# Graph network kernel, third part: order of VectorE's small work in a step, and eight weight places for the last 20 expert tiles

## The chip, the cores and the metric

One core of one Trainium2 chip. The metric is the device time of the whole program in microseconds (us), a median over several executions. The profile is of one further execution, taken by the hardware profiler.

## The reference

For N = 6250 nodes with D = 256 features and 206250 edges, four residual layers follow one another:

1. x += sum over edges of (LN(x) @ W[rel])[src] * w1, a relational graph layer with 16 relations;
2. x += a feed-forward layer on the half of the nodes with the largest router weights;
3. x += leaky(add @ W1.T + b1) + leaky(mul @ W2.T + b2), where side = the edge-weighted sum of LN(x) over the 100000 pairs' edges and the loops, add = h + side and mul = h * side;
4. x += a mixture of 8 experts, top 2 of 8 by gate, each expert relu(x @ ew1 + eb1) @ ew2 + eb2 with 512 hidden columns, the two results weighted by a softmax of the two gate logits.

Everything is float32. The "third part" of the kernel holds layers 3 and 4.

## The kernel before

The nodes are cut into BLOCKS = 49 blocks of 128. Every engine runs its own list of instructions, and semaphores alone order the engines against each other. Parts one and two (until about 3265 us) are untouched by the change.

**The third part as a pipeline of steps** (`step1(tile, node, pair)`, laid out by `all_steps1`, L389). In one step the engines work on three things: the side sums of block `tile`; the dense work, gates and slots of block `node` = tile - 1; and, from step 7 on, a pair of expert tiles (`pair`). There are 49 steps with a tile, and one more, the last, with node 48 and pair 42 only. A step has eight sub-steps, e = 0 to 7:

- *Side sums.* VectorE makes one-hot matrices (`side_onehots`, L1337: one wide compare and three or four plus three narrow ones per chunk) into ONEHOT_BUFS = 4 places of the arena. TensorE multiplies them (L2003), ScalarE copies the result out (L1698), and TensorE multiplies the result with the resident rows (L2017) and the one-hots with 24 fetched row blocks (L2029). GpSimd fetches those 24 row blocks of the next tile by indirect DMAs (L699), whose indices VectorE writes in two halves (`row_numbers`, L1373). At the end of the step VectorE takes the sum (`take_side`, L1385), and TensorE's next L2029 waits for that. The list AHEAD (L52) says which chunk's one-hots VectorE makes in which sub-step: chunk e + 3 in each, except that those of e = 2 stand in e = 3.
- *Node work.* e = 0: sum and product with the side sum (L1221, L1223), for which TensorE has transposed the rows; e = 2: the two dense results are added up and the statistics of the norm taken (L1231 to L926); e = 3: the normed block `h` is written (L937), and TensorE transposes it at e = 4 (L1783 `ps_t<-ident,h`); e = 5 and 6: the gate's 17 small operations.
- *Slots.* After the loop over e, TensorE's `count_picks` (L1981) counts how many lanes each expert gets. VectorE's `hand_over` (L1287) makes each lane's two slots from it, at e = 0 of the next step; GpSimd's `sort_rows` (L675) scatters `h` to those slots of sorted_d, behind the first three fetches of that step. `list_tiles` (L1489, 19 small instructions) lists the expert tiles that have become full; it stands at e = 2, between the statistics and the writing of `h`. `first_part` (L1312) adds the experts' bias part, and ScalarE stores the block to `out`.
- *Expert tiles.* A tile is 128 sorted rows of one expert. SyncE loads the rows (L508), 512 KB of first weights (L510) and 512 KB of second weights (L513) into two places each. TensorE transposes the rows, makes the hidden values (L2072, 16 instructions) and the output (L2080, 8 instructions); VectorE copies bias (L1453) and gate (L1461, L1462) and scales the output (`take_result`, L1469); GpSimd adds it to `out` with an indirect accumulating DMA (L688), one at a time.

**The end.** TILES = 106; tiles 0 to 85 ride in the steps (IN_LOOP = 86), 20 are left. VectorE lists the unfull tiles (`list_ends`) and makes node numbers for the lanes that pad them (`fill_rows`, L1540), for which TensorE gives one small product; GpSimd writes 8 pads to sorted_d (L725). Tiles 86 and 87 are loaded behind `list_ends`, tiles 88 to 105 behind the pads. In `load_tile` (L502) the second weights of tile j wait for the output of tile j - 2, and since SyncE takes its DMAs in order, the rows of tile j + 1 wait behind that. TensorE's order for tile j is: transposes of j, hidden values of j - 1, output of j - 2 (L2112).

Of the kernel before, what the change touches and what calls it, by code (L numbers as in the profile page):

```python
# [5 lines left out]
ALU = mybir.AluOpType  # L6
# [6 lines left out]
P = 128  # L13
# [38 lines left out]
AHEAD = ((3,), (4,), (), (5, 6), (7,), (8,), (9,), (10,))  # L52
# [12 lines left out]
LIST_STEPS, END_STEPS, PAD_STEPS = 17, 3, 8  # L65
assert max(n for _, n in CHUNKS) <= CHUNK and GATHERED == NCH * FETCH and NCH % ONEHOT_BUFS == 0
# [5 lines left out]
def gnn_kernel(nc, x, edge_ints, dst_lanes, src_lanes, norm0, norm1_lanes, wrel, wr, br, w1, b1, w2, b2,  # L72
# [9 lines left out]
    with ctx:  # L82
# [169 lines left out]
        far_all = stage3_arena(BLOCKS * GATHERED).rearrange("p (i b) -> p i b", b=GATHERED)  # L252
# [26 lines left out]
        wt2 = [v[:, KD * EHID:2 * KD * EHID].rearrange("p (c n) -> p c n", c=EC) for v in wt]  # L279
        pads = stage4(EXPERTS * ROW).rearrange("p (e c) -> p e c", c=ROW)  # L280
# [126 lines left out]

        def end_tiles(eng, tile):

            for j in range(IN_LOOP, IN_LOOP + 2):  # L410
                tile(j, j % 2, j // 2)
            with eng.Fori(IN_LOOP // 2 + 1, TILES // 2) as m:
                for q in range(2):
                    tile(2 * m + q, q, m)
# [15 lines left out]
        def _(sp):  # L430
# [144 lines left out]
            sp.wait_ge(r_tiles, 2 * BLOCKS + 2)  # L575
            sp.wait_ge(r_out, 32 * BLOCKS)
            hold(sp)
            for q in range(2):
                load_tile(IN_LOOP + q, q)
            sp.wait_ge(r_out, 32 * BLOCKS + 16 * EXPERTS)  # L580
            hold(sp)
            with sp.Fori(IN_LOOP // 2 + 1, TILES // 2) as m:  # L582
                for q in range(2):
                    load_tile(2 * m + q, q)
# [5 lines left out]
        def _(pool):  # L590
# [130 lines left out]
            add_result(IN_LOOP - 1, 1)  # L721
            pool.wait_ge(r_pads, 2)
# [4 lines left out]
            pool.wait_ge(r_first, 16 * BLOCKS)  # L727

            def tile(j, q, times):
                add_result(j, q)  # L730

            end_tiles(pool, tile)


        @block.vector
        def _(dve):
# [627 lines left out]
            def all_row_numbers():  # L1364
# [3 lines left out]
                then(dve.tensor_copy(far_all, far_lane))  # L1368
                then(dve.scalar_tensor_tensor(
                    out=far_all, in0=block_base[:, 0:GATHERED].unsqueeze(1).broadcast_to([P, BLOCKS, GATHERED]),  # L1370
                    scalar=float(P // BUCKET_STRIDE), in1=far_all, op0=ALU.mult, op1=ALU.add))
# [47 lines left out]
            def step1(tile, node, pair):  # L1419
                prev, prev_pair = earlier(node), earlier(pair)  # L1420
# [153 lines left out]
            def end_tile(j, q, times):  # L1574
                tile_bias(j, q)
                take_result(j - 2, q, END_BANKS)
                tile_gate(j, q, times)
# [11 lines left out]
            for c in range(ONEHOT_BUFS - 1):  # L1589
                side_onehots(0, c)  # L1590
            then(dve.memset(blank, 0.0))
# [9 lines left out]
            hand_over(BLOCKS - 1, IN_LOOP // 2 - 1)  # L1601
            first_part(BLOCKS - 1)
# [4 lines left out]
            for q in range(2):  # L1607
                tile_bias(IN_LOOP + q, q)
                if q == 0:
                    fill_rows()  # L1610
# [602 lines left out]
```

## Time and profile before

| | us |
|---|---|
| median of 3 runs | 5709.28 (5704.43 to 5715.72) |
| time of the profiled execution | 5688.81 |
| its span | 5687.0 |
| TensorE matmuls busy | 4853.6 (85%) |
| TensorE weight loads busy | 4207.3 (74%) |
| VectorE busy | 3465.0 (61%) |
| GpSimd busy | 3096.3 (54%) |
| ScalarE busy | 972.7 (17%) |

Time runs along the engines' instructions; "idle before" is the time in which an engine had nothing running just before an instruction, with what released it. The granted clock is TensorE's clock as a share of 2.4 GHz.

### The profile page before, as it was taken

What the parts mean: (1) busy time and instruction counts of PE and PEld (TensorE: products, weight loads), DVE (VectorE), ACT (ScalarE), POOL (GpSimd) and SP (SyncE); (2) the same over time, 40 slices, a digit from 0 to 9 for tenths busy, and PEclk for the clock granted to TensorE, in tenths of its full rate; (3) what the DMA queues carried; (4) which work ended last, traced back from release to release, by engine and by line L of the source; (5) the groups of instructions that cost most, each with busy time, mean ns of one, the idle gap of its engine ahead of it and who ended that gap; (6) DMA issues with size and microseconds to landing.
All of it is one profiled execution on the core that took longest, in us unless ns stands there. A gap on an engine that the chain in (4) does not pass through costs nothing. (4 is left out here: it accounts for less than half of the span.)

```text
span 5687.0 us, 104090 instructions
## 1 busy us (share of the span) xinstructions
PE 4853.6 (85%) x33120; PEld 4207.3 (74%) x33120; DVE 3465.0 (61%) x11432; ACT 972.7 (17%) x2154; POOL 3096.3 (54%) x3023
## 2 busy tenths in 40 slices
PE   6888886898999999999998179999999999999944
PEld 2333334888888888888887179999998999999934
DVE  3222224676667766766764678777777777777620
ACT  1111110111111111111111012222222222222211
POOL 0000004777777777777774077666666666666411
PEclk9999997999889998999998589999999999999967
DMA  3333333333333333333333334554554545554434
GB/s 151 125 125 129 133 129 123 106 106 107 106 106 105 107 105 106 106 107 105 106 106 92 119 106 120 151 142 142 147 153 142 144 142 147 151 142 142 139 94 107
DMA packets 376983, 699.83 MB, mean 123 GB/s; under 512 B 103400, under 2 KB 249584, under 8 KB 370128
## 3 DMA queue, kind: packets, MB, share of 16 engines
q0 software_dynamic: 154416, 394.55, 25.3%
q1 hardware_dynamic: 201328, 188.78, 10.9%
q10 hardware_dynamic: 21168, 115.61, 5.2%
q8 instruction: 37, 0.61, 0.0%
q14 instruction: 34, 0.28, 0.0%
HBM read 536.78 MB, written 156.86 MB: 122 GB/s over the span
## 5 line engine op out<-in xcount | busy, mean ns | idle before, releaser
L629 POOL DMA_INDIRECT ring<-table,idx x1617 | 1661.3, 1027 | 1347.2 <-DVE idx L866 856.2
L699 POOL DMA_INDIRECT arena<-table,far_idx x1176 | 1149.5, 977 | 867.7 <-DVE far_idx L1377 521.5
L1831 PE MATMUL ps_seg<-onehot,ring 128*128 128x64 f32 x6468 | 854.9, 299 | 103.7 <-DMA ring<-table,idx 103.4
L1831 PEld LDWEIGHTS ps_seg<-onehot,ring 128*128 128x128 f32 x6468 | 849.2, 216 | 109.7 <-issue 62.3
L2029 PE MATMUL ps_y<-arena 128*128 128x128 f32 x4704 | 621.7, 285 | 18.6 <-DMA arena<-table,far_idx 14.3
L2017 PE MATMUL ps_y<-ring,acc 128*128 128x128 f32 x4900 | 612.0, 275 | 0.0
L2029 PEld LDWEIGHTS ps_y<-arena 128*128 128x128 f32 x4704 | 588.5, 201 | 21.8 <-DMA arena<-table,far_idx 15.0
L2017 PEld LDWEIGHTS ps_y<-ring,acc 128*128 128x128 f32 x4900 | 580.0, 192 | 0.0
L1798 PE MATMUL ps_seg<-arena,hT 128*128 128x512 f32 x1176 | 541.1, 611 | 0.0
L1870 PEld LDWEIGHTS ps_y<-arena 128*128 128x128 f32 x3528 | 432.5, 198 | 101.6 <-DVE arena L992 85.5
L1870 PE MATMUL ps_y<-arena 128*128 128x102 f32 x3528 | 440.0, 281 | 62.2 <-DVE arena L992 62.0
L2003 PE MATMUL ps_seg<-arena 128*128 128x128 f32 x2646 | 392.4, 291 | 91.3 <-DVE arena L1350 91.3
L818 DVE COPY arena<-ps_seg 128x512 f32<-128x512 f32 x196 | 135.5, 691 | 533.3 <-PE ps_seg L1798 533.3
L2003 PEld LDWEIGHTS ps_seg<-arena 128*128 128x128 f32 x2646 | 353.8, 204 | 109.4 <-issue 107.0
L1798 PEld LDWEIGHTS ps_seg<-arena,hT 128*128 128x128 f32 x1176 | 228.8, 198 | 270.9 <-issue 270.9
L882 DVE TENSOR_SCALAR onehot<-iota_w,drel,ewt 128x64 f32<-128x64 f32 x1617 | 375.3, 333 | 13.5
L1345 DVE TENSOR_SCALAR arena<-iota_w,pair,pair_w 128x128 f32<-128x128 f32 x1323 | 379.0, 349 | 0.0
L1698 ACT ACTIVATE ring<-ps_seg 128x384 f32<-128x384 f32 (+1 forms) x392 | 209.2, 534 | 758.5 <-PE ps_seg L2003 758.3
L1350 DVE TENSOR_SCALAR arena<-iota_w,pair,pair_w 128x128 f32<-128x128 f32 x1176 | 335.5, 357 | 1.4 <-PE ps_y L2029 1.4
L688 POOL DMA_INDIRECT out_x<-w_sb x106 | 174.7, 1648 | 254.7 <-DVE w_sb L1469 203.3
L1783 PE MATMUL ps_t<-ident,h 128*128 128x128 f32 x294 | 74.8, 344 | 272.1 <-DVE h L810 144.7
L1671 ACT ACT_TABLE_LOAD x48 | 61.6, 1283 | 1414.6 <-DVE mv L926 1414.6
(315 smaller groups left out, 6508.8 us busy)
## 6 DMA issues: line engine op xcount, KB each, us to landing
table<-arena ACTq DMA_DIRECT2D x49, 2048.0 KB, 6.6
w_sb<-in_ew SPq DMA_DIRECT2D x106, 512.0 KB, 4.7
onehot<-in_ew SPq DMA_DIRECT2D x106, 512.0 KB
ring<-table,idx POOLq DMA_INDIRECT x1617
arena<-table,far_idx POOLq DMA_INDIRECT x1176
w_sb<-sorted_d SPq DMA_DIRECT2D x106, 132.5 KB, 3.6
xa<-in_x SPq DMA_DIRECT2D x49, 128.0 KB, 5.2
xb<-in_x SPq DMA_DIRECT2D x49, 128.0 KB
```

The source lines that it names most:

```text
L629: pool.indirect_dma_start(ring[:, s, t, :], None, table0, bass.IndirectOffsetOnAxis(ap=idx[:, s, t:t + 1], axis=0)).then_inc(l0["rows"][s] ...
L699: pool.indirect_dma_start(far_rows[:, n, :], None, table1, bass.IndirectOffsetOnAxis(ap=far_idx[:, n:n + 1], axis=0)).then_inc(x_rows[c // ...
L882: ins = dve.tensor_scalar(onehot[:, s, t, :], iota_w[:, 0:WIN], drel[:, s, t:t + 1], ewt[:, s, t:t + 1], ALU.is_equal, ALU.mult)
L1345: dve.tensor_scalar(side_src[buf][:, j, :], iota_w[:, :], pair[:, 1, b0 + j:b0 + j + 1], pair_w[:, b0 + j:b0 + j + 1], ALU.is_equal, ALU.mult)
L1350: ins = dve.tensor_scalar(far_to[buf][:, j, :], iota_w[:, :], pair[:, 1, b:b + 1], pair_w[:, b:b + 1], ALU.is_equal, ALU.mult)
L1698: act.activation(edge_sum[c % 2][:, 0:n * P], ps_edge[c % 2][:, 0:n * P], ACT.Copy).then_inc(e_out, 1)
L1798: ins = pe.matmul(t_banks[c % 4][:, :], hT[:, q, k * P:(k + 1) * P], wrel_sb[:, k, c * CH:(c + 1) * CH], start=(k == 0), stop=(k == KD - 1))
L1831: ins = pe.matmul(ps_sum[s][:, k * WIN:(k + 1) * WIN], ring[:, s, t, k * P:(k + 1) * P], onehot[:, s, t, :], start=(t == 0), stop=(t == TG ...
L1870: ins = pe.matmul(ps_tab[:, 0:2 * BUCKETS], at_rank[k % 2][:, t, :], fields[k % 2][:, t, :, :].rearrange("p a b -> p (a b)"), start=(k == ...
L2003: ins = pe.matmul(ps_edge[c % 2][:, j * P:(j + 1) * P], side_dst[c % ONEHOT_BUFS][:, j, :], side_src[c % ONEHOT_BUFS][:, j, :], start=True ...
L2017: ins = pe.matmul(ps_side[:, k * P:(k + 1) * P], rows, edge_sum[c % 2][:, j * P:(j + 1) * P], start=False, stop=(b == BUCKETS - 1), skip_g ...
L2029: ins = pe.matmul(ps_side[:, k * P:(k + 1) * P], far_rows[:, FETCH * c + j, k * P:(k + 1) * P], far_to[c % ONEHOT_BUFS][:, j, :], start=(c ...
```

## The change

It has two halves, in the steps and at the end.

In the steps: TensorE's `count_picks` moves from behind the loop over e into e = 7, ahead of the output of the pair's second tile and of the last side sum. VectorE's `hand_over` moves from e = 0 of the next step to the end of its own step, ahead of `take_side`. `list_tiles` moves from e = 2 to e = 3, behind the writing of `h` (in the last step to e = 1). The one-hots are always made LEAD = 3 chunks ahead, so chunk 5 moves from e = 3 to e = 2. The row numbers of the first half are made at e = 7 of the step before, those of the second half at e = 3 instead of 4; for this `far_all` has one more block, filled by a memset. GpSimd's `sort_rows` goes ahead of the step's first fetches.

At the end: the last 20 tiles' weights have eight places in the arena (free once the side sums are done); a tile's weights wait for the output of the tile eight back, and for the weights of the tile two back to have landed. Rows are loaded apart from weights: those of tiles 86 to 88 before the last block is sorted, of 89 and 90 behind it, of 91 and on behind the pads. VectorE handles tile 86 ahead of `list_tiles`, and tile 87 ahead of the pads; from tile 88 on, it takes the result of j - 1 (before: j - 2) ahead of bias and gate of j. TensorE finishes tiles 86 and 87 ahead of the pads' small product, and GpSimd adds tile 86 ahead of the pads. All of it is written out instead of looped.

```diff
-AHEAD = ((3,), (4,), (), (5, 6), (7,), (8,), (9,), (10,))
+LEAD = ONEHOT_BUFS - 1
+FULL_BY_LAST, FULL_AT_END, WEIGHT_BUFS = 2 * BLOCKS - 9, 2 * BLOCKS - 7, 8
-        far_all = stage3_arena(BLOCKS * GATHERED).rearrange("p (i b) -> p i b", b=GATHERED)
+        far_all = stage3_arena((BLOCKS + 1) * GATHERED).rearrange("p (i b) -> p i b", b=GATHERED)
+        end_wt = [arena[:, b * 2 * KD * EHID:(b + 1) * 2 * KD * EHID] for b in range(WEIGHT_BUFS)]
...
             load_pair(BLOCKS - 1, BLOCKS - 1 - FIRST_NODE)
-            sp.wait_ge(r_tiles, 2 * BLOCKS + 2)
+            def end_rows(j):
+                at_row = tile_register(sp, row_sp, 1, j, SPARE_ROW)
+                wait(sp, r_tr, j - 1)
+                wait(sp, r_gate, j - 1)
+                sp.dma_start(tok[j % 2], sorted_d[bass.ds(at_row, P), :]).then_inc(r_in[j % 2], 16)
+                hold(sp)
+            def end_weights(j):
+                buf = (j - IN_LOOP) % WEIGHT_BUFS
+                e = tile_register(sp, expert_sp, 0, j, EXPERTS - 1)
+                if j - WEIGHT_BUFS >= IN_LOOP:
+                    sp.wait_ge(r_y, j - WEIGHT_BUFS + 1)
+                sp.wait_ge(r_wt1[j % 2], 16 * (j // 2))
+                sp.wait_ge(r_wt2[j % 2], 16 * (j // 2))
...
+            sp.wait_ge(r_tiles, 2 * (BLOCKS - 1))
+            sp.wait_ge(r_out, 32 * (BLOCKS - 1))
+            sp.wait_ge(e_side, BLOCKS)
+            end_rows(IN_LOOP)
+            end_weights(IN_LOOP)
+            end_rows(IN_LOOP + 1)
+            for j in range(IN_LOOP + 1, FULL_BY_LAST):
+                end_weights(j)
+            for j in range(IN_LOOP + 2, FULL_BY_LAST):
+                end_rows(j)
+            sp.wait_ge(r_tiles, 2 * BLOCKS)
             sp.wait_ge(r_out, 32 * BLOCKS)
-            for q in range(2):
-                load_tile(IN_LOOP + q, q)
+            for j in range(FULL_BY_LAST, FULL_AT_END):
+                end_weights(j)
+                end_rows(j)
+            sp.wait_ge(r_tiles, 2 * BLOCKS + 2)
+            end_weights(FULL_AT_END)
             sp.wait_ge(r_out, 32 * BLOCKS + 16 * EXPERTS)
-            with sp.Fori(IN_LOOP // 2 + 1, TILES // 2) as m:
-                for q in range(2):
-                    load_tile(2 * m + q, q)
+            for j in range(FULL_AT_END, TILES):
+                end_rows(j)
+                if j + 1 < TILES:
+                    end_weights(j + 1)
...
@@ GpSimd, step1
+                    if c == 0 and prev is not None:
+                        sort_rows(prev)
                     if more:
                         fetch_rows(tile + 1, c)
-                    if c == 0 and prev is not None:
-                        sort_rows(prev)
@@ VectorE
+                then(dve.memset(far_all, 0.0))
@@ VectorE, step1
-                    if e == 0 and prev is not None:
-                        hand_over(prev, prev_pair)
...
-                    if e == 2 and prev is not None:
+                    if e == (1 if tile is None else 3) and prev is not None:
                         list_tiles(prev)
                     if tile is not None:
-                        for c in AHEAD[e]:
-                            side_ahead(tile, c)
-                    if more and e in (0, 4):
-                        row_numbers(tile + 1, e // 4)
+                        side_ahead(tile, e + LEAD)
+                    if more and e == 3:
+                        row_numbers(tile + 1, 1)
+                    if more and e == 7:
+                        row_numbers(tile + 2, 0)
                     if pair is not None:
                         tile_work(node, pair, e)
+                if node is not None:
+                    hand_over(node, pair)
                 if tile is not None:
                     take_side(tile)
@@ VectorE, the end
-            hand_over(BLOCKS - 1, IN_LOOP // 2 - 1)
             first_part(BLOCKS - 1)
+            end_tile(IN_LOOP)
             list_tiles(BLOCKS - 1)
             list_ends()
+            end_tile(IN_LOOP + 1)
+            end_result(IN_LOOP)
             dve.wait_ge(e_sum, NCH * BLOCKS)
             dve.memset(pads, 0.0).then_inc(r_blank, 1)
...
+            fill_rows()
+            for j in range(IN_LOOP + 2, TILES):
+                end_result(j - 1)
+                end_tile(j)
+            end_result(TILES - 1)
@@ TensorE, step1
+                    if e == 7 and node is not None:
+                        count_picks(node)
                     if pair is not None:
                         tile_work(node, pair, e)
-                if node is not None:
-                    count_picks(node)
                 if tile is not None:
                     sum_edges(tile, NCH - 1)
@@ TensorE, the end
+                end_turn(IN_LOOP)
+                end_turn(IN_LOOP + 1)
                 pe.wait_ge(d1["o0"], BLOCKS)
                 pe.wait_ge(r_relu, IN_LOOP)
+                end_hidden(IN_LOOP)
+                pe.wait_ge(r_res, IN_LOOP)
+                end_output(IN_LOOP)
+                end_hidden(IN_LOOP + 1)
+                end_output(IN_LOOP + 1)
                 pe.wait_ge(r_list, LIST_STEPS * BLOCKS + END_STEPS + PAD_STEPS)
...
+                end_turn(IN_LOOP + 2)
+                for j in range(IN_LOOP + 3, TILES):
+                    end_turn(j)
+                    end_hidden(j - 1)
+                    if j > IN_LOOP + 3:
+                        end_output(j - 2)
```

ScalarE's list follows the same order, without changed work.

## Rows read from the trace of the kernel before

**Rows 1.** The page, busy time of each engine over the span.

```profile
PE 4853.6 (85%) x33120; PEld 4207.3 (74%) x33120; DVE 3465.0 (61%) x11432; ACT 972.7 (17%) x2154; POOL 3096.3 (54%) x3023
```

**Rows 2.** TensorE by stretch: window: length, busy (count), granted clock, DMA share, GB/s.

```profile
3672.00:3716.00 44.00, 41.49 (x330) 0.96 0.50 146
5466.00:5660.00 194.00, 100.00 (x442) 0.75 0.43 113
```

**Rows 3.** Waits from 3600 to 5400 us: who for whom, us in total, times, longest.

```profile
POOL arena L699 <- DVE far_idx L1377: 293.1, 40, 7.9
DVE ring L1385 <- PE ps_y L2017: 261.0, 40, 6.7
PE ps_t L1783 <- DVE h L937: 99.8, 41, 2.5
```

**Rows 4.** Timeline of one step, 5314 to 5359 us: start, length, instruction [idle before].

```profile
5314.70 0.48 DVE L1385 SCALAR_TENSOR_TENSOR ring<-acc,general,ps_y 128x256 f32<-128x256 f32 x1 [6.67 <-PE ps_y L2017]
...
5317.57 0.16 DVE L1307 CAST slot_i<-slot_f 128x2 int32<-128x2 f32 x1
...
5321.78 1.03 PE L1968 MATMUL ps_seg<-gw_sb,base 128*128 128x256 f32 x4
...
5323.60 0.68 DVE L1231 TENSOR_TENSOR z<-ps_seg,gb_sb 128x512 f32<-128x512 f32 x1
...
5326.58 0.18 DVE L926 BATCH_NORM_AGGREGATE mv<-st 128x2 f32<-128x6 f32 x1
...
5332.38 0.47 DVE L937 TENSOR_SCALAR h<-xa,mv,rstd 128x256 f32<-128x256 f32 x1
...
5332.91 0.69 PE L1783 MATMUL ps_t<-ident,h 128*128 128x128 f32 x2 [2.52 <-DVE h L937]
...
5334.67 2.08 PE L2029 MATMUL ps_y<-arena 128*128 128x128 f32 x12
...
5359.13 0.48 DVE L1385 SCALAR_TENSOR_TENSOR ring<-acc,general,ps_y 128x256 f32<-128x256 f32 x1 [6.71 <-PE ps_y L2017]
```

**Rows 5.** Timeline, TensorE behind its wait for h, in an early and the last full step.

```profile
3382.27 0.69 PE L1783 MATMUL ps_t<-ident,h 128*128 128x128 f32 x2 [5.06 <-DVE h L937]
...
5376.08 0.44 PE L1783 MATMUL ps_t<-ident,h 128*128 128x128 f32 x2 [1.26 <-DVE h L937]
...
5377.02 1.50 PE L2029 MATMUL ps_y<-arena 128*128 128x128 f32 x12
```

**Rows 6.** Timeline of the last step and of the end, 5400 to 5660 us.

```profile
5400.80 0.48 DVE L1385 SCALAR_TENSOR_TENSOR ring<-acc,general,ps_y 128x256 f32<-128x256 f32 x1 [12.82 <-PE ps_y L2017]
...
5440.18 1.82 DVE L1606 MEMSET ring<- 128x2120 f32 x1 [0.51 <-DVE ends_i L1538]
...
5453.01 0.98 POOL L725 DMA_INDIRECT sorted_d<-ring,ends_i  x1 [15.31 <-DVE ring L1571]
...
5465.84 0.35 SPq L508 DMA_DIRECT2D w_sb<-sorted_d  x1
...
5468.10 0.66 PE L1783 MATMUL ps_t<-ident,w_sb 128*128 128x128 f32 x2 [16.83 <-DMA w_sb<-sorted_d]
...
5474.12 0.48 DVE L1469 TENSOR_SCALAR w_sb<-ps_y,w_sb 128x256 f32<-128x256 f32 x1 [19.36 <-PE ps_y L2080]
...
5475.56 0.35 SPq L508 DMA_DIRECT2D w_sb<-sorted_d  x1
...
5481.62 0.15 DVE L1461 COPY w_sb<-w_sb 128x1 f32 x1 [7.02 <-DMA out_x<-w_sb]
...
5482.27 0.17 DVE L1453 COPY w_sb<-eb_sb 128x4 f32 x1 [0.43 <-issue]
...
5659.05 0.35 SPq L508 DMA_DIRECT2D w_sb<-sorted_d  x1
```

**Rows 7.** DMA view, tile rows: first from 3560 to 5300 us, then from 5465 us.

```profile
w_sb<-sorted_d SPq DMA_DIRECT2D x78, 132.5 KB, 2.9
...
w_sb<-sorted_d SPq DMA_DIRECT2D x18, 132.5 KB, 3.8
```

More of the change, by code:

```diff
@@ L577, in _ @@
             hold(sp)
[L578 to L579 removed]
+            for j in range(FULL_BY_LAST, FULL_AT_END):
+                end_weights(j)
+                end_rows(j)
+            sp.wait_ge(r_tiles, 2 * BLOCKS + 2)
+            hold(sp)
+            end_weights(FULL_AT_END)
             sp.wait_ge(r_out, 32 * BLOCKS + 16 * EXPERTS)
             hold(sp)
[L582 to L584 removed]
+            for j in range(FULL_AT_END, TILES):
+                end_rows(j)
+                if j + 1 < TILES:
+                    end_weights(j + 1)
@@ L726, in _ @@
                                         pads[:, e, :], None).then_inc(r_out, 16)
[L727 to L732, printed above, removed]
+            for j in range(IN_LOOP + 1, TILES):
+                add_result(j, j % 2)
         @block.vector
@@ L1367, in all_row_numbers @@
                 then(dve.tensor_scalar(far_lane, far_lane, P.bit_length() - 1, None, ALU.logical_shift_right))
-                then(dve.tensor_copy(far_all, far_lane))
+                then(dve.memset(far_all, 0.0))
+                then(dve.tensor_copy(far_all[:, 0:BLOCKS, :], far_lane))
                 then(dve.scalar_tensor_tensor(
-                    out=far_all, in0=block_base[:, 0:GATHERED].unsqueeze(1).broadcast_to([P, BLOCKS, GATHERED]),
-                    scalar=float(P // BUCKET_STRIDE), in1=far_all, op0=ALU.mult, op1=ALU.add))
+                    out=far_all[:, 0:BLOCKS, :], in0=block_base[:, 0:GATHERED].unsqueeze(1).broadcast_to([P, BLOCKS, GATHERED]),
+                    scalar=float(P // BUCKET_STRIDE), in1=far_all[:, 0:BLOCKS, :], op0=ALU.mult, op1=ALU.add))
             def row_numbers(i, half):
@@ L1419, in step1 @@
             def step1(tile, node, pair):
-                prev, prev_pair = earlier(node), earlier(pair)
+                prev = earlier(node)
                 more = tile is not None and not (isinstance(tile, int) and tile == BLOCKS - 1)
                 for e in range(NCH):
-                    if e == 0 and prev is not None:
-                        hand_over(prev, prev_pair)
                     if e == 1 and prev is not None:
@@ L1572, in fill_rows, with end_tile, end_result @@
                                 ).then_inc(r_pads, 2)
[L1574 to L1577, printed above, removed]
+            def end_tile(j):
+                tile_bias(j, j % 2)
+                tile_gate(j, j % 2, j // 2)
+            def end_result(j):
+                take_result(j, j % 2, END_BANKS)
             dve.wait_ge(m_out[0], M_OUT * ((BATCHES + 1) // 2))
@@ L1588, in _ @@
             decode(0)
-            for c in range(ONEHOT_BUFS - 1):
+            for c in range(LEAD):
                 side_onehots(0, c)
+            row_numbers(1, 0)
             then(dve.memset(blank, 0.0))
@@ L1757, in tile_relu, with end_turned, end_relu @@
                 ins.then_inc(r_relu, 1)
-            def end_tile(j, q, times):
-                tokens_turned(j, q, END_BANKS)
-                if not (isinstance(j, int) and j == IN_LOOP):
-                    tile_relu(j - 1, 1 - q, END_BANKS)
+            def end_turned(j):
+                tokens_turned(j, j % 2, END_BANKS)
+            def end_relu(j):
+                tile_relu(j, j % 2, END_BANKS)
             block0(0)
@@ L2162, in _ @@
             pe.wait_ge(e_side, BLOCKS)
-            pe.wait_ge(r_slot, BLOCKS)
             all_results()
```

89 lines of the change are left out of this document (39 added, 50 removed).

## The prediction, made before the change was run

> **What bounds the kernel now.** I read the page first: TensorE's matmuls are busy 85% of the span, VectorE 61%, GpSimd 54% [rows 1]. Then I cut the span at the third part. In a steady step of it TensorE is busy 41.49 of 44 us at a granted clock of 0.96; at the end, from 5466 to 5660 us, only 100 of 194 us at 0.75 [rows 2]. So the steps are bound by TensorE with a small hole in each, and the end is bound by something else.
>
> The view of waits names the hole: TensorE waits for `h` 41 times, 99.8 us in all, 2.43 us each. VectorE itself waits 6.5 us per step for the last side sum, GpSimd 7.3 us per step for its indices [rows 3]. So neither is full; VectorE merely does its work in an order that brings `h` late. The timeline of a step shows that order, counted from the start of `take_side` at 5314.70: slots written until 3.0, statistics done at 12.1, then the tile list, `h` ready at 18.2. TensorE had been free since 15.7 [rows 4].
>
> The hole costs more than its length. Behind a wait of 2.52 us, TensorE's two transposes take 0.69 us and its 12 matmuls 2.08 us; behind a wait of 1.26 us they take 0.44 and 1.50 us [rows 4, 5]. After the longer wait the clock is granted at its lower level, 1.2 GHz, for some microseconds; after the shorter one it stays at 2.4 GHz. A full step measured from `take_side` to `take_side` shows the sum: 44.43 us with the long wait, 41.67 us with the short one (5359.13 to 5400.80) [rows 4, 6]. Of those 2.76 us, 1.26 is waiting, 1.5 is clock.
>
> The end: 17 tiles from 5465.84 to 5659.05, 11.37 us each [rows 6]. The chain of waits there goes output, issue of the second weights, rows of the next tile, transposes, hidden values, output. No weights in it are late; their order in SyncE's queue delays the rows.
>
> **The change, part by part.**
>
> *The hole in the step.* `hand_over` (from the end of `take_side`, 5315.18, to 5317.73: 2.6 us) and `list_tiles` (most of the 5.6 us between the end of L926 and the start of L937) no longer stand ahead of `h` [rows 4]. They don't simply subtract. The dense results are there at 8.1 (5322.81), and VectorE, which starts on them at 8.9 today, would be there earlier and wait; so the statistics end at 12.1 - 0.8 = 11.3. Behind them now stand the one-hots of chunk 5, four wide. Their price comes from the 5.9 us between the slots' end (5317.73) and L1231 (5323.60), which hold two chunks of three and three block-wide operations [rows 4]: at least 2.0 and at most 2.9 for a chunk; I take 2.5. With 0.8 for the bias copy, reciprocal and `h`, `h` is ready at 14.6, 1.1 us before TensorE asks for it at 15.7 [rows 4]. The hole closes, and with it the clock loss: 41.67 - 1.26 = 40.4 us per step.
>
> *What is late next.* VectorE's work per step stays the same. It has 6.5 us of waiting today [rows 3]; a step 4.0 us shorter leaves 2.5, of which about 2 goes into the new wait for the dense results. The slots are made while the last output and last side sum run, some 4 us, which covers their 2.6. GpSimd works 44.4 - 7.3 = 37.1 us per step [rows 3], under 40.4; the sorts ahead of the first fetch wait for slots that are now ready at the end of the step before. Both margins are thin, so I add 0.2 us: 40.6 us. **39 steps at 44.4 us become 39 x 3.8 = 148 us less.** The other ten: one with a wait of 5.06 us [rows 5], worth some 7, and nine with short waits of 1.3 to 1.6 us at full clock, worth 1.3 to 2.4 each as far as GpSimd allows; 20 us together.
>
> *The memset of `far_all`*, 1200 columns: 1.82 us for 2120 columns [rows 6] gives 1.0; TensorE waits for this stretch, so it counts in full. The other edits in the steps are moves and cost nothing while TensorE covers them: a slipped one-hot or index has several microseconds of cover, `take_side` none.
>
> *The end, before the pads.* Today the last step and the end take 5687.0 - 5400.8 = 286.2 us; rows of tile 88 go out 65.0 us after `take_side` [rows 6]. In the last step, `list_tiles` now runs while TensorE makes the dense results (5 us earlier `h`), and the slots come some 2.8 us earlier still. The pads start at 52.2 today [rows 6], at about 45 then, since tile 86's copies, tile 87's and the first result are put ahead of them. Tiles 86 to 90 run meanwhile. But rows of tile 91 wait for gate 89, that for the add of tile 87, and that stands behind the 8 pads on GpSimd, 10 us from 45 to 55; the add takes 5.5 more and the gate follows at about 61. So rows 91 go out at 61, where rows 88 went out at 65: three tiles and 4 us ahead.
>
> *The end, per tile.* The weights leave the chain, but the swap on VectorE puts gate j behind result j - 1, and rows j + 2 wait for gate j. The new cycle: output to result 0.6 us, bias and gate copy with their register loads 1.3 (0.43 idle and 0.17 for the bias, the gate likewise with two copies), rows 2.9, wake-up 0.1, transposes to end of output 5468.10 to 5474.1, 6.0: **10.9 us** [rows 6]. For the rows I have 2.3 (5465.84 to 5468.10, little beside them), 4.0 (5475.56 to 5479.56, behind second weights and beside an add), and medians of 2.9 in the steps and 3.8 at the end [rows 6, 7]. The adds remain beside them, the weights ahead of them do not, so I take 2.9. The add of tile j - 2, which gate j also waits for, lands 7.5 us after its result starts (5474.12 to 5481.62) [rows 6], inside a cycle. Fourteen cycles after rows 91, rows 105 go out at 61 + 14 x 10.9 = 214; from there to the end today's 28.0 us, less 0.9 for faster rows: 241. **286 - 241 = 45 us less.** With rows of 2.3 the cycle is 10.3 and the gain 54; with 4.0 it is 12.0 and the gain 29.
>
> The Trainium skill, "DMA: Bandwidth & Descriptors", section "Queues, rings and completion order", says that each DMA engine takes the descriptors of one ring in order and goes round between the queues. By that alone rows issued ahead of their weights on SyncE's ring would have only the add beside them and come nearer 2.3 us, and the end would give 54 us. The rows bear out the first half (2.3 against 4.0), and no row has the rows beside an add alone.
>
> **The sum:** 148 + 20 - 1 + 45 = 212 us. Against the profiled execution 5688.8 - 212 = 5477. That execution lies 20.5 us under the median of the three runs, and the change gives no reason for that to differ; against the median I predict **5497 us**.
>
> **The rivals.**
>
> *VectorE or GpSimd becomes the bound (chance 0.20).* For it: both margins are about 1 to 3 us, VectorE has a new wait in the middle, and GpSimd now has to wait at three places of the step (slots, second indices, first result). Against it: neither adds work. A step of 42.4 us gives 39 x 2.0 = 78, ten others 14, the end 42: about 133 less, 5576.
>
> *The end gains little (0.12).* Gate behind result makes a cycle of 12.0 us, and if the add of tile 87 comes later yet, the front of it is eaten too: the end gives 0 to 29 us instead of 45. Then 5513 to 5542. For it: the one measured pair of rows beside an add is 4.0.
>
> *Slower than before (0.03).* GpSimd's `sort_rows` now stands ahead of the fetches. If slots come late, the fetches for the next tile are late, and the next sort, whose landing the writing of `h` waits for, falls back as well. From a GpSimd lag of about 9 us it holds up `h` again: the sort takes 2.6 and must land by about 14. With 37.1 us of work and more than 8 us of waits the step passes 45.5 us, 1.1 more than today, and 39 of those eat the end's 45: the kernel is slower from there. A step of 46.0 gives 39 x 1.6 - 45 = 17 more, 5726. Against it: 7.3 us of GpSimd's step are free now.
>
> *The change doesn't do what it says (0.03).* `h` is held by another wait that today's hides (the input row, the earlier scatter), and the step stays as it is; the end alone gives 45: 5664. The earlier scatter speaks against it: it moves forward. I count nothing for a result within 0.2% but 0.01.
>
> **How the numbers follow.** The forecast has 0.61. Its own range is 5470 (40.4 us steps, 54 at the end) to 5525 (41.0, 29). Down to 5455 for what I can't see; up to 5580 it takes in the first two rivals; what is left out above and below is under 2 in 10. A measurement of this kernel tells about 0.2% (11 us) from no change. Faster by more: 0.61 + 0.20 + 0.12 + 0.03 = 0.96; within: 0.01; slower: 0.03.
>
> **What the changed profile would show.** A granted clock of 1.00 in steady steps, 40.4 to 40.8 us between two L1385, no wait of TensorE for `h`, VectorE's wait ahead of L1385 under 2 us, a new wait of it for the dense results, GpSimd's wait for indices under 4. At the end, rows 10.3 to 12 us apart, VectorE waiting for outputs instead of adds, TensorE for rows. Wrong it would be if `h` is still waited for over 1 us, if L1385's sum is late because VectorE is, or if the tiles at the end come at 12 us or more.

## The result, and the profile after

The changed kernel takes **5531.56 us** (median of 4 runs, 5499.23 to 5542.28) against 5706.85 for the one before (4 runs, 5698.20 to 5715.72): a ratio of 0.9671 (0.9640 to 0.9703). Forecast were 5497 us and a range of 5455 to 5580. The profiled execution took 5499.23 us, its span is 5497.4.

The page's busy line of the changed kernel, beside [rows 1]:

```profile
PE 4827.3 (88%) x33120; PEld 4188.9 (76%) x33120; DVE 3492.0 (64%) x11434; ACT 967.8 (18%) x2154; POOL 3105.4 (56%) x3023
```

The work is the same, the span is 190 us shorter. Then the windows, beside [rows 2] (length, then busy time and count of TensorE, its weight loads, VectorE, ScalarE and GpSimd, granted clock, DMA share, GB/s):

```profile
3672.00:3716.00 44.00, 44.00 (x369) 42.83 (x368) 36.66 (x151) 11.37 (x27) 30.90 (x30) 1.00 0.53 154
4000.00:5000.00 1000.00, 1000.00 (x8261) 970.79 (x8260) 828.78 (x3321) 270.86 (x618) 718.44 (x696) 1.00 0.55 160
...
5340.00:5480.00 140.00, 88.59 (x377) 79.03 (x376) 12.17 (x56) 20.98 (x69) 20.24 (x13) 0.68 0.47 123
```

Over 1000 us of steady steps TensorE has no hole left and its clock never falls. The end is still loose: 89 of 140 us at 0.68. The waits from 3600 to 5200 us, beside [rows 3] (total, times, longest):

```profile
DVE z L1264 <- PE ps_seg L2008: 69.8, 40, 2.4
...
POOL arena L734 <- DVE far_idx L1411: 56.3, 39, 2.3
DVE ring L1419 <- PE ps_y L2057: 50.9, 40, 1.3
```

TensorE's wait for `h` is gone. GpSimd's for its indices fell from 7.3 to 1.4 us a step, VectorE's ahead of `take_side` from 6.5 to 1.3, and its new wait for the dense results takes 1.7. The timeline of one steady step, beside [rows 4]:

```profile
4016.82 0.48 DVE L1419 SCALAR_TENSOR_TENSOR ring<-acc,general,ps_y 128x256 f32<-128x256 f32 x1 [1.27 <-PE ps_y L2057]
...
4024.95 0.69 DVE L1264 TENSOR_TENSOR z<-ps_seg,gb_sb 128x512 f32<-128x512 f32 x1 [1.74 <-PE ps_seg L2008]
...
4031.05 0.41 DVE L970 TENSOR_SCALAR h<-xa,mv,rstd 128x256 f32<-128x256 f32 x1 [0.15 <-DVE rstd L964]
...
4032.34 0.38 PE L1823 MATMUL ps_t<-ident,h 128*128 128x128 f32 x2
```

Counted from `take_side`, `h` is ready at 14.6 and TensorE transposes it at 15.5, without having waited.

**Step by step.** The table gives the time from one `take_side` to the next in the profiled executions (the last two columns, hand_next and four_places, are experiments 2 and 7):

| steps | before | after | hand_next | four_places |
|---|---|---|---|---|
| 1 to 7 | 32.2, 40.2, 35.9, 35.5, 35.5, 35.5, 41.7 | 31.9, 38.8, 38.9, 41.5, 40.7, 41.4, 43.4 | 31.9, 40.8, 36.3, 35.7, 35.5, 35.5, 40.2 | 31.9, 38.9, 39.5, 40.6, 37.6, 37.6, 40.2 |
| sum of 1 to 7 | 256.4 | 276.5 | 255.9 | 266.3 |
| steady, most of 8 to 47 | 44.4 | 40.30 | 40.3, some 40.4 to 41.1 | 40.30 |
| last | 41.67 | 40.20 | 40.19 | 40.19 |

The 41 steps from the eighth on give 162.8 us, the first seven *lose* 20.1. From the last `take_side` (5266.01) to the span's end it is 231.4 us, where it was 286.2 [rows 6]: 54.8 gained. The first `take_side` comes at 3337.4, where it came at 3329.5: 7.9 lost. 162.8 - 20.1 + 54.8 - 7.9 = 189.6 us, which is 5687.0 - 5497.4.

**What holds the early steps.** They have no expert tiles yet, so TensorE has little to do. The timeline around the `take_side` of step 3, after:

```profile
3444.19 0.89 DVE L1383 TENSOR_SCALAR arena<-iota_w,pair,pair_w 128x128 f32<-128x128 f32 x3
3445.00 0.16 DVE L1411 CAST far_idx<-arena 128x12 int32 x1
3445.07 0.15 DVE L1324 TENSOR_TENSOR g<-ps_seg,place_next 128x8 f32<-128x8 f32 x1
...
3446.76 0.20 DVE L1340 CAST slot_i<-slot_f 128x2 int32<-128x2 f32 x1
3446.93 0.48 DVE L1419 SCALAR_TENSOR_TENSOR ring<-acc,general,ps_y 128x256 f32<-128x256 f32 x1
...
3447.56 2.69 PE L2069 MATMUL ps_y<-arena 128*128 128x128 f32 x11 [3.68 <-DVE ring L1419]
```

VectorE goes through one-hots, indices and slots (L1324 to L1340, 1.9 us) without a pause, while TensorE already stands before L2069, which needs `take_side`. The wait is 3.68 us, and the 11 matmuls behind it take 2.69 us where 12 of them take 1.50 at full clock. In the waits from 3330 to 3620 us this is one row, and the late dense results another:

```profile
DVE z L1264 <- PE ps_seg L2008: 27.1, 7, 5.3
...
PE ps_y L2069 <- DVE ring L1419: 18.4, 5, 3.8
```

So there are two waits in a step: TensorE waits for VectorE's sum, and VectorE then waits for the dense results. The second wait hangs on the clock. In experiment 7, whose code is the same here, steps 5 to 7 have the same first wait without a loss of clock. Step 6 of the change, then step 6 of experiment 7: TensorE behind its wait, VectorE at the dense results, and the stretch between them (columns as in the windows above):

```profile
3529.74 2.90 PE L2069 MATMUL ps_y<-arena 128*128 128x128 f32 x12 [3.80 <-DVE ring L1419]
3541.24 0.69 DVE L1264 TENSOR_TENSOR z<-ps_seg,gb_sb 128x512 f32<-128x512 f32 x1 [4.88 <-PE ps_seg L2008]
3529.70:3541.20 11.50, 11.46 (x54) 10.41 (x55) 5.28 (x17) 1.98 (x3) 7.04 (x7) 0.63 0.23 74
```

```profile
3550.15 1.58 PE L2069 MATMUL ps_y<-arena 128*128 128x128 f32 x12 [3.79 <-DVE ring L1419]
3557.66 0.69 DVE L1264 TENSOR_TENSOR z<-ps_seg,gb_sb 128x512 f32<-128x512 f32 x1 [1.74 <-PE ps_seg L2008]
3550.10:3557.60 7.50, 7.45 (x54) 6.83 (x55) 5.19 (x17) 1.98 (x3) 5.73 (x6) 1.00 0.27 84
```

The same 54 matmuls take 11.5 us at a granted clock of 0.63 and 7.5 us at 1.00, and the step takes 41.4 us or 37.6. So of the loss per step some 2 us (35.5 to 37.6) are the slots in their new place, and some 3 to 4 us more are the clock where it falls. Before, the slots stood at the start of a step, in the time in which VectorE now waits.

**A tile at the end.** Beside [rows 6], the timeline of one tile's turn, after:

```profile
5355.42 0.48 DVE L1504 TENSOR_SCALAR w_sb<-ps_y,w_sb 128x256 f32<-128x256 f32 x1 [8.91 <-PE ps_y L2118]
5356.02 0.17 DVE L1488 COPY w_sb<-eb_sb 128x4 f32 x1
...
5356.66 0.15 DVE L1496 COPY w_sb<-w_sb 128x1 f32 x1 [0.47 <-issue]
...
5357.09 0.34 SPq L577 DMA_DIRECT2D w_sb<-sorted_d  x1
...
5359.31 0.66 PE L1823 MATMUL ps_t<-ident,w_sb 128*128 128x128 f32 x2 [3.94 <-DMA w_sb<-sorted_d]
...
5359.77 3.62 PE L2111 MATMUL ps_h<-w_sb,arena 128*128 128x128 f32 x16
...
5363.18 2.48 PE L2118 MATMUL ps_y<-arena,hid 128*128 128x256 f32 x8
5365.70 0.48 DVE L1504 TENSOR_SCALAR w_sb<-ps_y,w_sb 128x256 f32<-128x256 f32 x1 [8.82 <-PE ps_y L2118]
```

From the output's end to the rows' issue 1.7 us (result, bias, gate), from there to the transposes 2.2, from these to the output's end 6.35, much of it at the lower clock. The rows leave every 10.3 us (5346.72 to 5469.80: 12 turns, 10.26 each). The DMA view of 5340 to 5480 us, beside [rows 7] (count, size, median from issue to landing), has the rows at 2.1 us:

```profile
arena<-in_ew SPq DMA_DIRECT2D x24, 512.0 KB, 5.5
w_sb<-sorted_d SPq DMA_DIRECT2D x13, 132.5 KB, 2.1
```

### The profile page after: what moved, and what is told of

Same layout as the page of the kernel before. It is cut to its first block and busy times, and to the rows that moved or that the text cites. A ratio compares the mean times of both kernels' runs of the same rounds, so it can differ in the third digit from the quotient of the medians.

```text
span 5497.4 us, 103797 instructions
## 1 busy us (share of the span) xinstructions
PE 4827.3 (88%) x33120; PEld 4188.9 (76%) x33120; DVE 3492.0 (64%) x11434; ACT 967.8 (18%) x2154; POOL 3105.4 (56%) x3023
## 5 line engine op out<-in xcount | busy, mean ns | idle before, releaser
L2069 PE MATMUL ps_y<-arena 128*128 128x128 f32 x4704 | 603.4, 279 | 32.4 <-DVE ring L1419 18.4
L2069 PEld LDWEIGHTS ps_y<-arena 128*128 128x128 f32 x4704 | 566.6, 195 | 35.6 <-issue 19.2
L1910 PEld LDWEIGHTS ps_y<-arena 128*128 128x128 f32 x3528 | 429.6, 196 | 107.6 <-DVE arena L1025 92.8
L2043 PE MATMUL ps_seg<-arena 128*128 128x128 f32 x2646 | 372.2, 280 | 92.8 <-DVE arena L1383 92.8
L2043 PEld LDWEIGHTS ps_seg<-arena 128*128 128x128 f32 x2646 | 333.8, 193 | 112.2 <-issue 108.5
L1378 DVE TENSOR_SCALAR arena<-iota_w,pair,pair_w 128x128 f32<-128x128 f32 x1323 | 395.3, 362 | 0.0
L1383 DVE TENSOR_SCALAR arena<-iota_w,pair,pair_w 128x128 f32<-128x128 f32 x1176 | 342.3, 360 | 0.0
L723 POOL DMA_INDIRECT out_x<-w_sb x106 | 171.5, 1618 | 274.2 <-DVE w_sb L1504 189.6
L1894 PE MATMUL ps_seg<-arena,ones_bf 128*128 128x459 bf16 (+8 forms) x1764 | 240.5, 284 | 43.7 <-DVE arena L1011 32.2
## 6 DMA issues: line engine op xcount, KB each, us to landing
w_sb<-sorted_d SPq DMA_DIRECT2D x106, 132.5 KB, 5.1
```

The source lines that it names most:

```text
L1378: dve.tensor_scalar(side_src[buf][:, j, :], iota_w[:, :], pair[:, 1, b0 + j:b0 + j + 1], pair_w[:, b0 + j:b0 + j + 1], ALU.is_equal, ALU.mult)
L1383: ins = dve.tensor_scalar(far_to[buf][:, j, :], iota_w[:, :], pair[:, 1, b:b + 1], pair_w[:, b:b + 1], ALU.is_equal, ALU.mult)
L1894: pe.matmul(ps_rank[:, d * BUCKETS:end], ones_bf[:, :], tiles(0, SPLIT + 1 - d), start=(d == 1), stop=False, skip_group_check=True)
L1910: ins = pe.matmul(ps_tab[:, 0:2 * BUCKETS], at_rank[k % 2][:, t, :], fields[k % 2][:, t, :, :].rearrange("p a b -> p (a b)"), start=(k == ...
L2043: ins = pe.matmul(ps_edge[c % 2][:, j * P:(j + 1) * P], side_dst[c % ONEHOT_BUFS][:, j, :], side_src[c % ONEHOT_BUFS][:, j, :], start=True ...
L2069: ins = pe.matmul(ps_side[:, k * P:(k + 1) * P], far_rows[:, FETCH * c + j, k * P:(k + 1) * P], far_to[c % ONEHOT_BUFS][:, j, :], start=(c ...
```

## The experiments

All are edits of the changed kernel and compute the whole reference. The first four ran on one chip beside runs of the kernel before (median 5703.96), the other four on one chip beside others (5716.05). "End" is the time from the last `take_side` to the span's end.

**1. The end alone.** All edits in the steps are undone; only the end is new.

```diff
-                    if c == 0 and prev is not None:
-                        sort_rows(prev)
                     if more:
                         fetch_rows(tile + 1, c)
+                    if c == 0 and prev is not None:
+                        sort_rows(prev)
...
+                    if e == 0 and prev is not None:
+                        hand_over(prev, prev_pair)
...
-                    if e == (1 if tile is None else 3) and prev is not None:
+                    if e == 2 and prev is not None:
                         list_tiles(prev)
```

(and AHEAD, `row_numbers`, `count_picks` and the memset as in the kernel before)

> Steps as in the kernel before, end as in the changed one. My theory: the end is worth 54.8 us (from the last take_side, L1385 or L1419, to the end of the span 286.2 before, 231.4 after), so about 55 us less than before; steady steps stay at 44.4 us, the five early steps at 35.5 us. Rival: the end gains part of its time from the steps (slots ready earlier), then 45 us or less.

Measured: 5661.91 us, ratio 0.9921 (0.9890 to 0.9953). The steps are those of before (44.4 us), the end 233.6. So the end's gain stands by itself, 52.6 us, and adds to that of the steps. The median fell by 42 us only, but the profiled execution had lost 23.5 us ahead of its first `take_side` (3353.0 against 3329.5), in code that the edit does not touch; the last section comes back to this.

**2. The slots back to the start of the next step.** The tile list stays behind `h`.

```diff
-                    if c == 0 and prev is not None:
-                        sort_rows(prev)
                     if more:
                         fetch_rows(tile + 1, c)
+                    if c == 0 and prev is not None:
+                        sort_rows(prev)
...
+                    if e == 0 and prev is not None:
+                        hand_over(prev, prev_pair)
...
-                if node is not None:
-                    hand_over(node, pair)
```

> The changed kernel, but VectorE makes the slots at the start of the next step again, and GpSimd sorts behind the first fetches again. Theory: in the early steps without expert tiles VectorE is the bound, because its 2.6 us for the slots now stand behind its new wait for the dense results instead of filling it; then these steps fall from 38.9 to 41.5 us to some 35 us or less, the steady steps stay at 40.3 to 40.6, and the kernel gains 20 to 35 us on the changed one. Rival (GpSimd's fetches are the bound of the early steps): they stay near 38 to 41 us.

Measured: 5478.50 us, ratio 0.9602 (0.9570 to 0.9635), faster than the change itself. The first seven steps take 255.9 us again, the steady ones stay at 40.3 (mostly). From the first `take_side` to the last it is 1911.8 us, after the change 1928.6. TensorE hardly waits for `h` (5 times from 3600 to 5200 us, 1.6 us in all). So the early slots gave 3.8 us in the 41 steps from the eighth on (1652.1 against 1655.9) and cost 20.6 us in the first seven. The steps and the end together are 15.6 us shorter than with the change (2144.4 against 2160.0 from the first `take_side` on); the traces don't place the rest of the 53 us between the two medians, which come from two chips.

**3. GpSimd's sorts back behind the first fetches**, all else as changed.

```diff
-                    if c == 0 and prev is not None:
-                        sort_rows(prev)
                     if more:
                         fetch_rows(tile + 1, c)
+                    if c == 0 and prev is not None:
+                        sort_rows(prev)
```

> The changed kernel with only GpSimd's sorts put behind the first three fetches again. Theory (VectorE's order is the bound of the early steps): nothing changes by more than 5 us. Rival (the sorts ahead of the fetches hold up GpSimd, and through the indices VectorE): early steps fall below 37 us, 10 to 25 us less.

Measured: 5524.15 us, ratio 0.9672 (0.9639 to 0.9705). The first seven steps sum up to 276.1 us: the loss is still there, so GpSimd's order is not its cause.

**4. The tile list back ahead of `h`**, the slots early.

```diff
-                    if e == (1 if tile is None else 3) and prev is not None:
+                    if e == 2 and prev is not None:
                         list_tiles(prev)
```

> The changed kernel with list_tiles put back between the statistics and the writing of h. Theory: h comes 5 us later, some 3.5 to 4 us after TensorE asks for it; TensorE waits for it, its clock falls behind the wait, and a steady step takes 44 us or more again: some 150 us more than the changed kernel. Rival (moving the slots alone gave most of the gain): steps of 41 to 42 us, under 70 us more.

Measured: 5720.15 us, ratio 1.0049 (1.0020 to 1.0077). The steady steps take 44.2 to 46.7 us, some 45.6: with the list's place alone put back, the whole gain of the steps is gone, and they are longer than before. Its waits from 3600 to 5200 us:

```profile
PE ps_t L1823 <- DVE h L970: 131.0, 35, 4.0
...
DVE z L1264 <- PE ps_seg L2008: 61.8, 35, 2.4
```

TensorE waits 3.7 us a step for `h`, where it waited 2.43 [rows 3]. Why longer than before stands in the timeline of one step, whose `take_side` starts at 4192.88:

```profile
4201.02 0.69 DVE L1264 TENSOR_TENSOR z<-ps_seg,gb_sb 128x512 f32<-128x512 f32 x1 [1.74 <-PE ps_seg L2008]
...
4208.73 0.17 DVE L1556 COPY w_sb<-w_sb 128x8 f32<-128x8 f32 x1
4209.02 0.69 DVE L1375 TENSOR_TENSOR arena<-iota_w,pair 128x512 f32<-128x512 f32 x1
4209.63 1.17 DVE L1378 TENSOR_SCALAR arena<-iota_w,pair,pair_w 128x128 f32<-128x128 f32 x4
4210.73 0.84 DVE L1383 TENSOR_SCALAR arena<-iota_w,pair,pair_w 128x128 f32<-128x128 f32 x3
...
4211.84 0.41 DVE L970 TENSOR_SCALAR h<-xa,mv,rstd 128x256 f32<-128x256 f32 x1
```

Behind the list stand the one-hots of chunk 5 (2.5 us), which the change moved ahead of `h` and this edit leaves there; in the kernel before they stood behind `h`. The early slots by themselves bring `h` forward a little, since VectorE takes the dense results at 8.1 us instead of 8.9. With experiments 1 and 2 this makes a table:

| steady step, us | list ahead of `h` | list behind `h` |
|---|---|---|
| slots in the next step | 44.4 (before, experiment 1; chunk 5 behind `h`) | 40.3 (experiment 2) |
| slots in their own step | 45.6 (experiment 4; chunk 5 ahead of `h`) | 40.3 (the change) |

Two things follow. With all the other moves in place, the list's place decides (45.6 against 40.3), and with the list behind `h` the early slots are worth next to nothing in a steady step. But the 1.2 us between 44.4 and 45.6 aren't the price of the early slots: the two kernels differ by chunk 5 too, with its 2.5 us ahead of `h`. Nor is the rival refuted that the early slots alone would have closed a good part of the hole. An estimate from these rows: without chunk 5 `h` would be ready at 17.0 to 17.4 us here, 1.3 to 1.8 us after TensorE asks for it (15.7), and in the kernel before steps with waits of 1.26 and 1.62 us took 41.7 and 42.0 us at full clock. No run has the list, the slots, chunk 5, the row numbers or `count_picks` moved alone in the kernel before.

**5. At the end, the results one tile later.** Ahead of gate j VectorE takes result j - 2 instead of j - 1, so that the gate doesn't wait for output j - 1.

```diff
             for j in range(IN_LOOP + 2, TILES):
-                end_result(j - 1)
-                end_tile(j)
+                tile_bias(j, j % 2)
+                if j > IN_LOOP + 2:
+                    end_result(j - 2)
+                tile_gate(j, j % 2, j // 2)
+            end_result(TILES - 2)
             end_result(TILES - 1)
```

> The changed kernel, but in the end VectorE takes the result of tile j - 2 instead of j - 1 ahead of the gate of j, as the kernel before does. Theory: the cycle of 10.3 us per tile goes from output over result, gate, rows to the next output, because the gate stands behind the result of j - 1. With j - 2 the gate waits for the add of j - 2 instead (7.5 us from the start of its result to the gate), but that round takes two tiles: (0.6 + 7.3 + 0.4 + 2.5 + 6) / 2 = 8.4 us per tile, 25 to 30 us less than the changed kernel. Rival (the eight weight places alone gave the shorter cycle, and rows or weights bound it): 10 us per tile as now, no gain.

Measured: 5496.09 us, ratio 0.9623 (0.9565 to 0.9682). Rows leave every 7.8 us, the end takes 198.6 us (231.4 with the change). The timeline of one turn:

```profile
5381.32 0.15 DVE L1496 COPY w_sb<-w_sb 128x1 f32 x1 [6.56 <-DMA out_x<-w_sb]
5381.75 0.35 SPq L577 DMA_DIRECT2D w_sb<-sorted_d  x1
5382.10 0.48 DVE L1504 TENSOR_SCALAR w_sb<-ps_y,w_sb 128x256 f32<-128x256 f32 x1
5383.37 1.57 POOL L723 DMA_INDIRECT out_x<-w_sb  x1 [6.24 <-DVE w_sb L1504]
```

The gate copy of tile j waits for the add of tile j - 2, since that DMA reads its node numbers from the place that the copy writes. The chain is gate j, result j - 1, add j - 1, gate j + 1. The gain is near the one expected, but not for its reason: this round takes one tile in 7.8 us, not two in 16.8.

**6. Four places for gate and node number.** As 5, but gate and node number of a tile no longer share a place with those of the tile two on, and gate j now goes ahead of result j - 2. New names `end_gate` and `end_node`, four each; gate j waits for add j - 4.

```diff
-                tile_gate(j, j % 2, j // 2)
+                end_gate_copy(j)
... (from here on in `end_gate_copy`, which is new)
+                dve.wait_ge(r_in[j % 2], 16 * (j // 2 + 1))
+                wait(dve, r_add, 16 * (j - 3))
+                hold(dve)
+                dve.tensor_copy(end_gate[j % 4], tok[j % 2][:, bass.ds(GATES_AT + e, 1)])
+                dve.tensor_copy(end_node[j % 4], tok[j % 2][:, NODE_AT:ROW].bitcast(I32)).then_inc(r_gate, 1)
```

> The changed kernel with four places for gate and node number at the end, so that a gate is copied as soon as its rows have landed and waits neither for a result nor for the add just before it. Theory: rows are then two tiles ahead, TensorE has no wait for them, and the end is bound by the adds one behind the other, 4.6 to 5.5 us per tile, or by TensorE (4.2 us at the full clock): 60 to 85 us less than the changed kernel. Rival: the weights, two tiles in flight and 5.5 us from issue to landing, or the low clock (6 us) bound it at 6 to 8 us per tile: 35 to 60 us less.

Measured: 5464.25 us, ratio 0.9556 (0.9501 to 0.9610). Rows leave every 6.4 us, the end takes 170.1 us: 61.3 less than with the change, of which 32.8 came with experiment 5 and 28.5 with the places and the gate's order, which no run separates. The adds bound it (experiment 8 shows them), at a cycle longer than the 4.6 to 5.5 us expected.

**7. Four weight places instead of eight.**

```diff
-FULL_BY_LAST, FULL_AT_END, WEIGHT_BUFS = 2 * BLOCKS - 9, 2 * BLOCKS - 7, 8
+FULL_BY_LAST, FULL_AT_END, WEIGHT_BUFS = 2 * BLOCKS - 9, 2 * BLOCKS - 7, 4
```

> The changed kernel with four instead of eight weight places at the end. Theory: no weights are waited for in the end's cycle, four places hold enough (the weights of tile j + 1 wait for the output of j - 3), so nothing changes: within 5 us. Rival (eight places make the gain): the weights come late, 15 us or more slower.

Measured: 5512.60 us, ratio 0.9672 (0.9609 to 0.9735). The end takes 231.2 us, with eight places 231.4: places five to eight are worth nothing while rows leave every 10.3 us. By chance it showed something else: its first seven steps sum up to 266.3 us, though their code is the change's. The early loss is not one fixed size: with early slots and a late list, four kernels took 276 us for those steps (the change and experiments 3, 5 and 6) and this one 266. The 10 us lie in its steps 5 to 7, in which TensorE kept a clock of 1.00.

**8. What was learned, together**: the slots of 2, the places of 6, and the adds of both first tiles ahead of the pads.

```diff
-            add_result(IN_LOOP, 0)
+            add_end(IN_LOOP)
+            add_end(IN_LOOP + 1)
             pool.wait_ge(r_pads, 2)
...
+            end_result(IN_LOOP + 1)
             fill_rows()
```

> Both mendings together: slots at the start of the next step and sorts behind the first fetches (hand_next), four places for gate and node number (four_gates), and the result and the add of tile 87 ahead of the pads. Theory: the gains add, as they lie in different stretches: the steps of hand_next (early ones 35.5, steady ones 40.3 to 40.6 us) and an end of some 145 to 170 us from the last take_side instead of 231: about 5400 us, 0.945 to 0.95 of the kernel before. Rival: what the end gains is given back where the pads' writes, adds and weights meet, then 5430 or more.

Measured: 5429.07 us, ratio 0.9502 (0.9453 to 0.9551): faster than both kernels. Steps 1911.2 us, end 170.8: the gains of 2 and 6 add up, at the long end of what was expected for the end, and the median is 29 us over the 5400 that were expected. The adds ahead of the pads gave nothing over experiment 6 (170.1). What bounds its end stands in its timeline and its waits from 5374 to 5440 us:

```profile
5386.89 1.55 POOL L733 DMA_INDIRECT out_x<-w_sb  x1 [4.68 <-DMA out_x<-w_sb]
...
5393.24 1.55 POOL L733 DMA_INDIRECT out_x<-w_sb  x1 [4.79 <-DMA out_x<-w_sb]
...
5399.57 1.56 POOL L733 DMA_INDIRECT out_x<-w_sb  x1 [4.77 <-DMA out_x<-w_sb]
```

```profile
DVE w_sb L1625 <- DMA out_x<-w_sb: 39.8, 8, 5.5
POOL out_x L733 <- DMA out_x<-w_sb: 33.5, 7, 4.9
```

Each add waits for the one before to land, 4.7 to 4.8 us, and takes 1.55 itself: 6.33 us, the cycle of the tiles. The adds, one at a time, are the bound now. The Trainium skill, "DMA: Bandwidth & Descriptors", section "Rules for kernel authors", says that an accumulating DMA reads its destination and writes it later with nothing holding the bytes in between, so that another one's addition can be lost. One token's row can be in tiles of two experts, so by that the adds stay in series. No run here tried them otherwise.

## Why the prediction was right, and where it was not

The sign and the range held, and the likeliest case was the one that came; the median lies 35 us over the forecast, 22 of them in the profiled execution too (5499.2 against 5477). That the sum came so near is in part luck: its terms missed by +14.8 us (steps from the eighth on against the 39), -40.1 (the others), -6.9 (the memset's stretch) and +9.8 (the end).

- **The hole in the step: right.** `h` was forecast ready at 14.6 us and is ready at 14.6. In the steady steps the wait and the lower clock went together, as [rows 4, 5] had it: no wait and a clock of 1.00 here, waits of 3.7 us and steps of 45.6 in experiment 4. The step was put at 40.6, with 0.2 us of care in it that wasn't needed: it is 40.30. The 41 steps from the eighth on gave 162.8 us, against 148 for 39 of them (these alone gave 159.5). The prediction credited both `hand_over` and `list_tiles`; experiment 2 shows that with the other moves the list's is enough. The prediction had counted that rightly: of the slots' 2.6 us it let `h` gain only 0.8, since VectorE then waits for the dense results instead.
- **"The other ten ... 20 us together": the step that failed.** Forecast was a gain of 20 us; the first seven lost 20.1, and the eighth and the last gained 3.3. The gain was inferred from TensorE's waits for `h` in those steps, as if the slots' new place were free there. "The slots are made while the last output and last side sum run" holds only where there is an output of a pair. In the first seven steps VectorE is the one without slack, and the slots stand ahead of `take_side`, of which the prediction itself said that it has no cover. Its last operation already came without a wait in steps 3 to 6 before the change. Some 2 us a step are the slots themselves, and the rest is TensorE's clock, which fell behind its wait for the sum in steps 3 to 7. It is the first rival (VectorE becomes the bound), in seven steps of 49. Experiment 2 gives the 20 us back, experiment 3 excludes GpSimd.
- **The memset: right in size.** The third part begins 7.9 us later; 6.5 of them are there already at the first of 32 reductions ahead of it (3128.5 us before, 3135.0 after), in unchanged code. The 1.4 that are left are the memset: it takes 1.06 us, forecast 1.0, with 0.3 us of idle time ahead of it.
- **The end: right mechanism, one term too big.** Rows of tile 91 left 61.5 us after `take_side` (forecast 61), held by the add of tile 87 behind the pads, and the weights left the chain. Of the cycle, the rows with wake-up were put at 3.0 us and took 2.2 (landing in 2.1 instead of 2.9), result to gate 1.9 and took 1.7, TensorE 6.0 and took 6.35; it is 10.3 instead of 10.9, and the end gave 54.8 us instead of 45. The gain is what followed from the rule on ring order of the Trainium skill, "DMA: Bandwidth & Descriptors", "Queues, rings and completion order": 54. The trace agrees: with the rows ahead of their weights on SyncE's ring and an add beside them, 2.2 us pass from issue to the transposes, as with the rows that had little beside them (2.3). The prediction had taken 2.9, the median of the steps [rows 7], and said that no row showed the case; but that median mixes two kinds. In a step the rows of a pair's first tile are ahead of all the pair's weights, those of the second are behind the first's weights. One such pair before, issued at 4163.05 and 4165.56 us, from issue to landing:

```profile
w_sb<-sorted_d SPq DMA_DIRECT2D x1, 132.5 KB, 2.1
...
w_sb<-sorted_d SPq DMA_DIRECT2D x1, 132.5 KB, 4.7
```

From 3560 to 5300 us the first kind took 2.0 to 2.5 us and the second 3.4 to 5.3. So the trace of before had the right term, 2.1, and with it the end comes near the 54 us.
- **Profiled execution and median.** They were taken to stand as before, 20.5 us apart. They stand 32 us apart: the profiled execution is the fastest of four. The last section shows where that can come from.
- **The rivals.** VectorE or GpSimd as the bound of every step: GpSimd has 1.4 us of waits for its indices left and VectorE 3.0, so neither is, but by no more than this. The slower case named GpSimd's sorts; experiment 3 shows their order to be worth nothing either way. A way to become slower that was not among the rivals is the list ahead of `h` together with chunk 5 (experiment 4, 0.49% slower).

**What stays open:** why TensorE's clock fell behind a wait of 3.8 us in step 6 of one execution and not in another with the same code. What the early slots are worth without the list's move. How much of the end's 54.8 us came from the rows' order on the ring and how much from the order of result and gate; only the number of weight places is excluded, by experiment 7. And whether more tiles in flight could be had at the end if an add's rows were known not to meet those of the one before; that was not tried.

## What to carry to other kernels

When two blocks of work are taken off the path to a late operand, ask of each by itself what the engine does in the time it frees: the one ahead of another wait (the slots ahead of the dense results) frees only what the other wait leaves (0.8 of 2.6 us here), and in its new place it can hold up the next operand. Check a move against every kind of step in the pipeline, not the steady one alone: here the filling steps had another bound and gave 20 us back. In a chain with several round trips, look first at the order and at the small shared places that tie them (results one tile later gave 33 us, then two more places each for two columns, with the gate ahead of the result, 28) before adding big ones (four more weight places gave nothing at a cycle of 10.3 us). And look at what a median mixes before it goes into a sum: the 2.9 us stood for no transfer's own case.

## What the runs showed of the hardware

- Device time varies ahead of the changed code. The first `take_side` of ten profiled executions came at 3327.5, 3329.5, 3333.3, 3337.4, 3353.0, 3360.3, 3360.4, 3361.0, 3365.7 and 3386.5 us, 59 us apart, while the first indirect fetch of the program came at 906.4 to 911.7 in all. The code between them is the same but for the memset and the first row numbers. Kernels that differ in the third part alone are therefore better compared from the first `take_side` on: before 2357.5 us, the change 2160.0, experiment 8 2082.0. What differs in part two was not looked into.
- In the early steps of the change, waits of 3.31 and 3.80 us were followed by matmuls at the lower clock (12 in 2.90 us each). But in steps 5 to 7 of experiment 7 waits of 3.8 us were not (12 in 1.58 us, clock 1.00 over the step), so such a wait doesn't always bring the lower clock. Behind steady steps with no wait at all the clock was 1.00 for 1000 us. At the end of the change, with 3.9 us of wait in every 10.3, the granted clock was 0.68. In experiment 8, with waits from nothing to 2.8 us in each turn of 6.3, it was 0.90 up to the last output:

```profile
5374.00:5424.10 50.10, 37.92 (x214) 33.04 (x214) 6.91 (x33) 11.85 (x39) 14.00 (x9) 0.90 0.65 168
```

- The same 132.5 KB of rows landed in 2.0 to 2.5 us when issued ahead of 1 MB of weights on SyncE's queue, and in 3.4 to 5.3 us behind it (before, 3560 to 5300 us).
